# Gated cross-attention with routed experts on one core: set-up loads moved behind the first attention steps

## The chip, the core and the metric

The kernel runs on one core of a Trainium2 chip. TensorE multiplies matrices, VectorE, ScalarE and GpSimd work on tiles in SBUF (VectorE and ScalarE on PSUM too), and SyncE (SP) issues most DMAs, one after the other in the order of its program. The metric is the time of one execution in microseconds of device time; three runs were taken of the kernel before, and one further execution was profiled. In the profile L529 is line 529 of the kernel; PE is TensorE, PEld its weight loads, DVE VectorE, ACT ScalarE, POOL GpSimd, SPq the queue of SP.

## The reference

One token sequence x (2048 x 256) takes a gated cross-attention onto a context (1601 x 192), then a gated mixture of 16 experts. Cut to what matters here:

```
xn  = layernorm(x)
q   = xn @ Wq + bq;  k = ctx @ Wk + bk;  v = ctx @ Wv + bv      # 16 heads of 16
out = softmax(q k^T / 4) v                                      # all in float32
x   = x + tanh(g_xattn) * (relu(out @ W1 + b1) @ W2 + b2)       # the MLP: W1 256x512, W2 512x256
xn  = layernorm(x)
p   = softmax(xn @ Wg + bg, over tokens); each expert takes its 64 best tokens of the 2048
x   = x + tanh(g_ffn) * scatter_add(three expert layers on those tokens, weighted by p)
```

## The kernel before

**Steps.** The attention runs in 16 steps: four blocks of 512 tokens times four groups of four heads, the groups inside the block (step n is block n // 4, group n % 4). A step goes over 13 tiles of 128 keys. For each key tile and head TensorE makes the scores (L1442, into a ring of three PSUM banks), ScalarE takes the exponential into one of three probability buffers (L952), and TensorE multiplies by the values (L1427, `times_v`). Softmax needs the maximum of each row: for each step 52 chunks of row maxima are computed ahead, as a product into PSUM (TensorE, L1334 and L1339) that VectorE reduces (L1049 and L1051). They run 68 chunks ahead: one step and 16 chunks. So the preparation makes the chunks 0 to 67, and step 0 makes the last 36 of group 1 and then, from its tenth key tile on, the first 16 of group 2. The first chunk of a group waits in `row_max` of TensorE for `q_loaded` and `k_relaid` of that group. When a step's maxima are complete, VectorE makes them negative (L1061), TensorE transposes them (L1350), VectorE splits them in two parts (L1071, L1074), and SP's `put_neg` (L574) puts them as two more rows beside q; the scores of the next step wait for these.

**Split and relay.** Each projection of k or q comes in chunks: `PROJ` lists 16, chunks 0 to 3 the keys of head half 0, 4 and 6 to 8 those of half 1, 5 and 9 the q of token block 0, 10 to 15 the q of blocks 1 to 3 (even numbers half 0). ScalarE copies a chunk out of PSUM (L861), rounds it to a high part (L864), VectorE or GpSimd subtracts it to get the low part (L715 for GpSimd), and SP's `store` (L529) writes both parts to DRAM. There are six split buffers, `SPLIT`, used in turn. They lie in memory that the steps use for other things: chunks 12 and 13 in the first two probability buffers, 14 and 15 in `split_own` under the third, 10 in `att_raw` and `pv_raw`, 11 in `x2` and `cand_space`. SP reads k back in another layout, one `relay_k(g)` of four DMAs per head group (L537, L539; 1.2 MB), and q for each step with `load_q` (L560, L562; four DMAs).

**Queues.** Order on each engine is the order of the program. On SP, after `relay_k(1)` and `load_q(Step(1))`, came: the MLP's loads (`load_mlp`, eight DMAs, 1.2 MB in all: w1, b1, w2, b2, the router's weights and biases, the offsets), the zeros for `odd_sum` (2 MB, written to DRAM), the stores 6 to 9, `relay_k(2)` and `relay_k(3)`, the stores 10 and 11, `put_neg(Step(0))`, the stores 12 to 15, and then the steps' own DMAs, the first of which is `load_q` for step 2. ScalarE waited, between the last chunk of the preparation and step 0, until all of the last six stores (`stored[10]` to `stored[15]`) and the MLP's loads had landed; TensorE waited for the MLP's loads at the same place, and VectorE too, after its chunk 67: it then scaled b2 by the gate (L1173) and copied the offsets into the row ids (L1174). GpSimd adds the scaled b2 to x (16 instructions, L742) behind that. The MLP of a block runs inside the steps of the next block, so its weights are first needed in step 4; b2's sum too.

The order of TensorE's work in the preparation is the list `PROLOGUE`, which mixes the chunks of maxima with the projections that are left.

Of the kernel before, what the change touches and what calls it, by code (L numbers as in the profile page):

```python
# [28 lines left out]
T, D, C, S = 2048, 256, 192, 1601  # L29
# [11 lines left out]
QT = QB // 128  # L41
# [35 lines left out]
ON_VECTOR = [c for c in range(NPROJ) if c not in ON_GPSIMD]  # L77
SPLIT_BUFS = 6
SPREAD = 0.85


MLP_UNITS, LN_UNITS = ["w1_0", "w1_1", "w1_2", "w1_3", "w2_0", "w2_1"], ["tr0", "tr1", "lg"]
# [171 lines left out]
def flamingo(nc, const, x, ctx_t, wq, b_qk, wk, wv, bv, w1, b1, w2, b2, wg, bg, gates, ew, eb, out):  # L254
    es = ExitStack()
    with es:
# [229 lines left out]
        def _(sp):  # L486
# [127 lines left out]
            def store_logits(b):  # L614
# [19 lines left out]
            store(4)  # L634
            relay_k(1)
            load_q(Step(1))
            load_mlp()
            sp.wait_ge(zeros_ready, 1)
            sp.dma_start(odd_sum.rearrange("(p t) d -> p t d", p=128),
                         zeros[:, :].rearrange("p (o d) -> p o d", o=1).broadcast_to([128, T // 128, D])  # L640
                         ).then_inc(odd_zero, 16)
            for c in range(6, 12):
                store(c)
                if c == 9:
                    relay_k(2)
                    relay_k(3)
            put_neg(Step(0))
            for c in range(12, NPROJ):
                store(c)

            def load_experts(groups, upto):

# [8 lines left out]
            def step(s):  # L661
                if s.n0 >= 1:
                    move_attention(s.after(-1))
                if s.n0 == STEPS - 1:
                    spread_inverses(s)
                if s.n0 == STEPS - 2:
                    load_experts(0, 2)
                if s.n0 == 1:
                    for c in range(9, NPROJ):
                        sp.wait_ge(stored[c], 32)  # L670
                prev = Step(s.n0 - NG, s.r)
                if s.n0 + 2 < STEPS:
                    wait(sp, scores_ready, s.count(TILES, -TILES))
                    load_q(s.after(2))
                if s.n0 >= NG and s.g == 0:
                    spread_inverses(prev)
                if s.n0 >= 2 * NG and s.g == 0:
                    store_x2(Step(s.n0 - 2 * NG))
                    store_xn2(Step(s.n0 - 2 * NG))
                    store_logits(Step(s.n0 - 2 * NG))  # L680
                if s.n0 == STEPS - 2:
                    store_x2(prev)
                    store_xn2(prev)
                    store_logits(prev)
                    sp.wait_ge(logit_stored, 16 * (NB - 1))
                    sp.dma_start(chunk_logits, logit_scr.rearrange("e (c n) -> (e c) n", c=NC)
                                 ).then_inc(chunk_in, 16)
                if s.n0 + 1 < STEPS:
                    put_neg(s.after(1))
# [142 lines left out]
        def _(act):  # L832
# [49 lines left out]
            for what, i in [u[:2] for u in PROLOGUE if u[0] != "max" and u[2]]:  # L882
# [7 lines left out]
                        x_normal(i + 1)  # L890
                else:
                    values(i)
            for c in range(NPROJ - SPLIT_BUFS, NPROJ):
                act.wait_ge(stored[c], 32)

            act.wait_ge(mlp_in, 16 * LATE_LOADS)

            def unit(s, name):

                if name == "neg":  # L900
                    return
                b = Step(s.n0 - NG, s.r)
                ps_m = bank(s, name)
                if name.startswith("w1_"):
                    m = int(name[3])
                    wait(act, spare_filled, b.use(name) + 1)
                    cols = slice(0, QB) if s.n0 == STEPS else slice(int(name[4]) * QB // 2, (int(name[4]) + 1) * QB // 2)
                    act.activation(hidden[:, m, cols], ps_m[:, 0:cols.stop - cols.start], ACT.Relu,
                                   bias=b1_sb[:, m:m + 1]).then_inc(spare_free, 1)
                elif name.startswith("tr"):  # L910
                    wait(act, spare_filled, b.use(name) + 1)
                    act.activation(xn2_t[:, int(name[2]), :], ps_m[:, :], ACT.Copy).then_inc(spare_free, 1)
                elif name == "lg":
                    wait(act, spare_filled, b.use(name) + 1)
                    if s.n0 == STEPS:
                        for t in range(QT):
                            last = act.activation(finalists[:, TOP + t * 128:TOP + (t + 1) * 128],
                                                  ps_m[32 * t:32 * t + EX, 0:128], ACT.Identity, bias=bg_sb[:, :])
                        last.then_inc(last_logits, 1)
                    for t in range(QT):  # L920
                        at = b.block(scale=QB) + t * 128
                        last = act.activation(logits[:, at:at + 128], ps_m[32 * t:32 * t + EX, 0:128], ACT.Identity,
                                              bias=bg_sb[:, :])
                    last.then_inc(spare_free, 1)
# [5 lines left out]
            def pv_copy(s):  # L930

                wait(act, pv_done, s.count(KT, KT))
                if s.n0 >= 2:
                    wait(act, att_moved[s.g % 2], s.halves(ATT_DMAS))
                    wait(act, den_moved[s.g % 2], s.halves(16))
                act.activation(pv_raw[:, s.g % 2, :], ps_v[:, :], ACT.Copy).then_inc(pv_out, 1)

            def step(s):
# [3 lines left out]
                for kt in range(KT):  # L942
                    keys = 128 if kt < KT - 1 else KLAST
                    for h in range(HG):
                        if h == 2:
                            for name in units.get(kt, []):
                                unit(s, name)
                        j = HG * kt + h
                        wait(act, scores_ready, s.count(TILES, j + 1))
                        if h == 0 and s.n0 * KT + kt >= 3:  # L950
                            wait(act, pv_done, s.count(KT, kt - 2))
                        act.activation(probs(s, kt)[0:keys, h, :], score_bank(s, j)[0:keys, :], ACT.Exp,  # L952
                                       scale=SCALE).then_inc(exp_done, 1)
                    if kt == 0 and s.n0 >= 1:
# [29 lines left out]
        def _(dve):  # L984
# [155 lines left out]
            def between(s, kt):  # L1140

                prev = Step(s.n0 - NG, s.r)
                if s.n0 >= NG and s.g == 0 and kt == 2:
                    denominators(prev)
                if s.n0 >= NG:
# [18 lines left out]
            for at, (_, i) in enumerate(u for u in PROLOGUE if u[0] == "max"):  # L1164
# [3 lines left out]
                if i == ACH + 3:  # L1168
                    for j in range(2):
                        neg_to_parts(Step(0), j)  # L1170
            dve.wait_ge(mlp_in, 16 * LATE_LOADS)
            dve.wait_ge(gates_ready, 1)
            dve.tensor_scalar(b2_sb[:, :], b2_sb[:, :], gate[:, 0:1], None, ALU.mult).then_inc(b2_scaled, 1)  # L1173
            dve.tensor_copy(last_id, off[:, 3:3 + QT])  # L1174
            run_steps(dve, step)

            def top_rounds(values, places, src, done):
# [91 lines left out]
        def _(pe):  # L1269
# [82 lines left out]
            def unit(s, name):  # L1352
# [8 lines left out]
                if name.startswith("w1_"):  # L1361
                    m, n = int(name[3]), int(name[4])
                    if m == 0 and n == 0:
                        pe.wait_ge(att_scaled, b.block(1, 2))
                    for k in range(2):
                        last = pe.matmul(ps_m[:, 0:QB // 2], w1_sb[:, k, m * 128:(m + 1) * 128],  # L1366
# [138 lines left out]
                        transpose_neg(Step(0))  # L1505
            pe.wait_ge(proj_free, NPROJ + KT)
            pe.wait_ge(ones_in, 32 * NG)
            pe.wait_ge(mlp_in, 16 * LATE_LOADS)
            run_steps(pe, step)

            last, past = Step(STEPS - 1), Step(STEPS)
# [157 lines left out]
```

## Time and profile before

| | us |
|---|---|
| median of three runs | 808.49 (805.53 to 809.09) |
| the profiled execution, its own time | 807.96 |
| its span, first to last instruction | 806.2 |
| TensorE busy in the span | 713.8 (89%) |
| VectorE busy | 605.2 (75%) |
| ScalarE busy | 519.1 (64%) |
| GpSimd busy | 107.4 (13%) |

All times in the timelines count from the start of the span. The difference between the profiled execution's own time and its span, 1.8 us, lies around the span. A busy share is a mean over stages that are bound by different things, so the stage of the change has to be read by itself.

### The profile page before, as it was taken

The numbers are of one execution on the slowest core, as the hardware profiler recorded it, in microseconds if no ns is written. First come the engines' busy times: TensorE is split into PE (matmuls) and PEld (weight loads), VectorE is DVE, ScalarE is ACT, GpSimd is POOL, SyncE is SP. The second block draws the span as 40 slices with busy tenths as digits, with TensorE's granted clock in tenths as the row PEclk, the third lists the DMA queues.
The fourth block names the chain that finished last, engine by engine and source line by source line (L and its number), as shares of the span: only waits on it lengthen the run. The fifth ranks groups of instructions, "written<-read, shape, count | busy, mean of one in ns | idle before, by whom it ended". The sixth has DMA issues, their size and how long they took to land.

```text
span 806.2 us, 12238 instructions
## 1 busy us (share of the span) xinstructions
PE 713.8 (89%) x4482; PEld 317.4 (39%) x4482; DVE 605.2 (75%) x1171; ACT 519.1 (64%) x1033; POOL 107.4 (13%) x114
## 2 busy tenths in 40 slices
PE   7999659999999999999999999999999999836950
PEld 4734223333333433444334444433445322434520
DVE  2268729999999988999898989989778975366320
ACT  3526128888787788777888877788776889430200
POOL 0222330000000100003010000111000301343560
PEclk9979759999999999999999999999999999977995
DMA  5788830100001010001031010003010631692235
GB/s 153 214 139 257 175 115 2 28 2 27 6 24 30 28 28 2 28 2 28 9 102 28 2 28 2 28 2 109 2 28 2 213 107 28 207 299 62 37 31 110
DMA packets 42776, 54.86 MB, mean 68 GB/s; under 512 B 7066, under 2 KB 33707, under 8 KB 42332
## 3 DMA queue, kind: packets, MB, share of 16 engines
q1 hardware_dynamic: 39052, 47.97, 21.2%
q0 software_dynamic: 2576, 5.25, 3.5%
q10 hardware_dynamic: 1088, 0.85, 0.5%
q8 instruction: 36, 0.59, 0.3%
q14 instruction: 24, 0.20, 0.1%
HBM read 35.36 MB, written 18.24 MB: 66 GB/s over the span
## 4 chain that ended last, share of the span: by engine, by line
PE 78%; DVE 6%; ACT 6%; DMA 4%; issue 2%; SPq 2%; POOL 0%; ACTq 0%; POOLq 0%
PE ps_v L1427 24%; PE ps_s L1442 15%; PE ps_a L1334 15%; PE ps_s L1285 4%; PE ps_a L1371 3%; PE ps_a L1366 3%; PE ps_s L1580 3%; DVE cmax L1049 3%; ACT region L952 2%; PE ps_a L1339 2%; PE ps_s L1308 1%; ACT split_own L952 1%; DMA q_scr<-split_own 1%; PE ps_s L1273 1%; DMA ctx_sb<-in_ctx_t 1%
## 5 line engine op out<-in xcount | busy, mean ns | idle before, releaser
L1049 DVE TENSOR_REDUCE cmax<-ps_a 128x1 f32<-128x512 f32 x768 | 483.4, 683 | 83.0 <-PE ps_a L1334 78.6
L952 ACT ACTIVATE region<-ps_s 128x512 f32<-128x512 f32 (+1 forms) x543 | 289.6, 602 | 94.5 <-PE ps_s L1442 71.8
L1442 PE MATMUL ps_s<-rows 50*128 50x512 f32 (+1 forms) x807 | 290.5, 448 | 24.4 <-ACT region L952 14.9
L1334 PE MATMUL ps_a<-rows 48*128 48x512 f32 x768 | 274.7, 452 | 4.0 <-DVE cmax L1049 3.2
L1442 PEld LDWEIGHTS ps_s<-rows 50*128 50x128 f32 (+1 forms) x807 | 129.4, 184 | 137.4 <-ACT region L952 86.8
L1334 PEld LDWEIGHTS ps_a<-rows 48*128 48x128 f32 x768 | 125.1, 189 | 133.4 <-DVE cmax L1049 110.9
L952 ACT ACTIVATE split_own<-ps_s 128x512 f32<-128x512 f32 (+1 forms) x264 | 142.4, 601 | 38.0 <-PE ps_s L1442 36.7
L1427 PE MATMUL ps_v<-region 128*17 128x512 f32 (+1 forms) x1112 | 149.7, 611 | 2.2 <-ACT region L952 1.4
L1427 PE MATMUL ps_v<-split_own,region 128*17 128x512 f32 (+1 forms) x552 | 72.6, 598 | 0.8 <-ACT split_own L952 0.8
L756 POOL TENSOR_TENSOR xn_t<-split_own,att_raw 128x512 f32<-128x512 f32 (+1 forms) x8 | 10.1, 1283 | 264.6 <-DMA split_own<-inv_scr 264.6
L1273 PE MATMUL ps_s<-zeros 128*128 128x256 f32 x96 | 26.3, 438 | 16.0 <-DVE finalists L1189 14.1
L761 POOL TENSOR_SCALAR std<-moments 128x4 f32<-128x4 f32 x3 | 0.7, 232 | 275.4 <-DVE moments L1001 275.4
L1427 PEld LDWEIGHTS ps_v<-region 128*17 128x17 f32 (+1 forms) x1112 | 18.6, 96 | 46.2 <-issue 30.7
L1051 DVE TENSOR_REDUCE cmax<-ps_a 128x4 f32<-128x264 f32 x64 | 25.3, 427 | 6.0 <-PE ps_a L1339 4.6
L1339 PEld LDWEIGHTS ps_a<-rows 48*128 48x128 f32 x256 | 27.4, 192 | 4.4 <-DVE cmax L1051 3.5
L1273 PEld LDWEIGHTS ps_s<-zeros 128*128 128x128 f32 x96 | 21.0, 223 | 20.2 <-issue 14.4
L1366 PE MATMUL ps_a<-xn_t,w_sb 128*128 128x256 f32 x96 | 27.1, 405 | 1.7 <-DVE cmax L1049 1.7
L1371 PE MATMUL ps_a<-w_sb,xn_t 128*128 128x128 f32 x192 | 27.8, 288 | 0.8 <-DVE cmax L1049 0.7
L979 ACT ACTIVATE xn_t<-ps_s,eb_sb 128x256 f32<-128x256 f32 x16 | 7.6, 473 | 32.4 <-PE ps_s L1580 32.4
L1339 PE MATMUL ps_a<-rows 48*128 48x66 f32 x256 | 28.3, 265 | 0.0
L1580 PE MATMUL ps_s<-region,xn_t 128*64 128x256 f32 x192 | 27.1, 407 | 0.0
L1371 PEld LDWEIGHTS ps_a<-w_sb,xn_t 128*128 128x128 f32 x192 | 23.2, 191 | 9.2 <-issue 5.4
(152 smaller groups left out, 490.6 us busy)
## 6 DMA issues: line engine op xcount, KB each, us to landing
region<-in_ew SPq DMA_DIRECT2D x10, 1024.0 KB, 11.1
rows<-q_scr SPq DMA_DIRECT2D x32, 128.0 KB, 2.8
rows<-k_scr SPq DMA_DIRECT2D x6, 400.5 KB, 10.3
rows<-q_scr SPq DMA_DIRECT2D x32, 64.0 KB, 2.8
odd_sum<-zeros SPq DMA_DIRECT2D x1, 2048.0 KB, 13.7
out<-x SPq DMA_DIRECT2D x4, 512.0 KB, 6.2
out<-odd_sum POOLq DMA_DIRECT2D x1, 2048.0 KB, 13.0
att_raw<-pv_raw SPq DMA_DIRECT2D x60, 32.0 KB, 2.0
```

The costliest lines, as they stand in the source:

```text
L952: act.activation(probs(s, kt)[0:keys, h, :], score_bank(s, j)[0:keys, :], ACT.Exp, scale=SCALE).then_inc(exp_done, 1)
L1049: dve.reduce_max(into[:, h % 2, h // 2, t, c:c + 1], bank, AX.X).then_inc(a_free, 1)
L1051: dve.reduce_max(into[:, h - HG, :, t - 1:t + 1, WIDE].rearrange("p a t -> p t a"), bank[:, 0:2 * PG * REST].rearrange("p (t a n) -> p t a ...
L1273: pe.matmul(ps_s[:, 0, 0:D], zeros[:, 0:128], zeros[:, :], start=True, stop=True)
L1285: last = pe.matmul(ps_s[:, fill % RING, 0:n], w[0:rows, k, m * 128:(m + 1) * 128], src[0:rows, k, c0:c0 + n], start=k == 0, stop=k == 1)
L1334: last = pe.matmul(bank, scores_of(q_rows[s.g][rows, h // 2, t * 128:(t + 1) * 128]), scores_of(k_rows[s.g][rows, h // 2, c * 512:(c + 1) ...
L1339: last = pe.matmul(bank[:, at * REST:(at + 1) * REST], scores_of(q_rows[s.g][rows, a, tile * 128:(tile + 1) * 128]), scores_of(k_rows[s.g] ...
L1366: last = pe.matmul(ps_m[:, 0:QB // 2], w1_sb[:, k, m * 128:(m + 1) * 128], att_t[:, k, n * QB // 2:(n + 1) * QB // 2], start=k == 0, stop= ...
L1371: last = pe.matmul(ps_m[:, 0:128], hidden[:, k, t * 128:(t + 1) * 128], w2_sb[:, k, d * 128:(d + 1) * 128], start=k == 0, stop=k == 3)
L1427: last = pe.matmul(ps_v[32 * h:32 * h + DH + 1, :], v_cols[s.g][0:keys, kt, h, :], probs(s, kt)[0:keys, h, :], start=kt == 0, stop=kt == K ...
L1442: pe.matmul(score_bank(s, j)[0:keys, :], scores_of(k_rows[s.g][rows, h // 2, kt * 128:kt * 128 + keys]), scores_of(q_rows[s.g][rows, h // ...
L1580: last = pe.matmul(ps_l[a % 3][h * TOP:(h + 1) * TOP, 0:D], h_in[:, a, k, h * TOP:(h + 1) * TOP], w_exp[:, l, 2 * a + h, k, :], start=k == ...
```

## The change

`load_mlp` and the zeros move from ahead of the stores to the first two steps of SP's program: the MLP's loads to step 0 (ahead of `load_q` for step 2), the zeros to step 1 (behind the attention moves, ahead of `load_q` for step 3). `relay_k(2)` and `relay_k(3)` move behind all stores. `put_neg(Step(0))` now stands ahead of the last two stores, 14 and 15, rather than ahead of the last four. ScalarE's one block of waits ahead of step 0 is taken apart: it waits for a store ahead of the first exponential that writes where that store reads (12 at key tile 0, 13 at key tile 1, 14 and 15 at key tile 2, and 10 and 11 at the first copy of values). The waits of ScalarE and TensorE for the MLP's loads move to the first W1 unit; VectorE's wait, the scaling of b2 and the copy of the ids move to the first key tile of step 2.

```diff
@@ -77,6 +77,7 @@
 ON_VECTOR = [c for c in range(NPROJ) if c not in ON_GPSIMD]
 SPLIT_BUFS = 6
 SPREAD = 0.85
+SPLITS_IN = {"probs0": [12], "probs1": [13], "probs2": [14, 15], "pv_raw": [10, 11]}
 
 
 MLP_UNITS, LN_UNITS = ["w1_0", "w1_1", "w1_2", "w1_3", "w2_0", "w2_1"], ["tr0", "tr1", "lg"]
@@ -634,19 +635,20 @@
             store(4)
             relay_k(1)
             load_q(Step(1))
-            load_mlp()
-            sp.wait_ge(zeros_ready, 1)
-            sp.dma_start(odd_sum.rearrange("(p t) d -> p t d", p=128),
-                         zeros[:, :].rearrange("p (o d) -> p o d", o=1).broadcast_to([128, T // 128, D])
-                         ).then_inc(odd_zero, 16)
-            for c in range(6, 12):
+            for c in range(6, NPROJ - 2):
                 store(c)
-                if c == 9:
-                    relay_k(2)
-                    relay_k(3)
             put_neg(Step(0))
-            for c in range(12, NPROJ):
+            for c in range(NPROJ - 2, NPROJ):
                 store(c)
+            relay_k(2)
+            relay_k(3)
+
+            def zero_odd():
+
+                sp.wait_ge(zeros_ready, 1)
+                sp.dma_start(odd_sum.rearrange("(p t) d -> p t d", p=128),
+                             zeros[:, :].rearrange("p (o d) -> p o d", o=1).broadcast_to([128, T // 128, D])
+                             ).then_inc(odd_zero, 16)
 
             def load_experts(groups, upto):
 
@@ -665,7 +667,10 @@
                     spread_inverses(s)
                 if s.n0 == STEPS - 2:
                     load_experts(0, 2)
+                if s.n0 == 0:
+                    load_mlp()
                 if s.n0 == 1:
+                    zero_odd()
                     for c in range(9, NPROJ):
                         sp.wait_ge(stored[c], 32)
                 prev = Step(s.n0 - NG, s.r)
@@ -890,11 +895,6 @@
                         x_normal(i + 1)
                 else:
                     values(i)
-            for c in range(NPROJ - SPLIT_BUFS, NPROJ):
-                act.wait_ge(stored[c], 32)
-
-            act.wait_ge(mlp_in, 16 * LATE_LOADS)
-
             def unit(s, name):
 
                 if name == "neg":
@@ -903,6 +903,8 @@
                 ps_m = bank(s, name)
                 if name.startswith("w1_"):
                     m = int(name[3])
+                    if m == 0:
+                        act.wait_ge(mlp_in, 16 * LATE_LOADS)
                     wait(act, spare_filled, b.use(name) + 1)
                     cols = slice(0, QB) if s.n0 == STEPS else slice(int(name[4]) * QB // 2, (int(name[4]) + 1) * QB // 2)
                     act.activation(hidden[:, m, cols], ps_m[:, 0:cols.stop - cols.start], ACT.Relu,
@@ -930,6 +932,9 @@
             def pv_copy(s):
 
                 wait(act, pv_done, s.count(KT, KT))
+                if s.n0 == 0:
+                    for c in SPLITS_IN["pv_raw"]:
+                        act.wait_ge(stored[c], 32)
                 if s.n0 >= 2:
                     wait(act, att_moved[s.g % 2], s.halves(ATT_DMAS))
                     wait(act, den_moved[s.g % 2], s.halves(16))
@@ -949,6 +954,9 @@
                         wait(act, scores_ready, s.count(TILES, j + 1))
                         if h == 0 and s.n0 * KT + kt >= 3:
                             wait(act, pv_done, s.count(KT, kt - 2))
+                        if h == 0 and s.n0 == 0 and kt < len(prob_slots):
+                            for c in SPLITS_IN[f"probs{kt}"]:
+                                act.wait_ge(stored[c], 32)
                         act.activation(probs(s, kt)[0:keys, h, :], score_bank(s, j)[0:keys, :], ACT.Exp,
                                        scale=SCALE).then_inc(exp_done, 1)
                     if kt == 0 and s.n0 >= 1:
@@ -1140,6 +1148,11 @@
             def between(s, kt):
 
                 prev = Step(s.n0 - NG, s.r)
+                if s.n0 == 2 and kt == 0:
+                    dve.wait_ge(mlp_in, 16 * LATE_LOADS)
+                    dve.wait_ge(gates_ready, 1)
+                    dve.tensor_scalar(b2_sb[:, :], b2_sb[:, :], gate[:, 0:1], None, ALU.mult).then_inc(b2_scaled, 1)
+                    dve.tensor_copy(last_id, off[:, 3:3 + QT])
                 if s.n0 >= NG and s.g == 0 and kt == 2:
                     denominators(prev)
                 if s.n0 >= NG:
@@ -1168,10 +1181,6 @@
                 if i == ACH + 3:
                     for j in range(2):
                         neg_to_parts(Step(0), j)
-            dve.wait_ge(mlp_in, 16 * LATE_LOADS)
-            dve.wait_ge(gates_ready, 1)
-            dve.tensor_scalar(b2_sb[:, :], b2_sb[:, :], gate[:, 0:1], None, ALU.mult).then_inc(b2_scaled, 1)
-            dve.tensor_copy(last_id, off[:, 3:3 + QT])
             run_steps(dve, step)
 
             def top_rounds(values, places, src, done):
@@ -1361,6 +1370,7 @@
                 if name.startswith("w1_"):
                     m, n = int(name[3]), int(name[4])
                     if m == 0 and n == 0:
+                        pe.wait_ge(mlp_in, 16 * LATE_LOADS)
                         pe.wait_ge(att_scaled, b.block(1, 2))
                     for k in range(2):
                         last = pe.matmul(ps_m[:, 0:QB // 2], w1_sb[:, k, m * 128:(m + 1) * 128],
@@ -1505,7 +1515,6 @@
                         transpose_neg(Step(0))
             pe.wait_ge(proj_free, NPROJ + KT)
             pe.wait_ge(ones_in, 32 * NG)
-            pe.wait_ge(mlp_in, 16 * LATE_LOADS)
             run_steps(pe, step)
 
             last, past = Step(STEPS - 1), Step(STEPS)
```

## Rows read from the trace of the kernel before

**Rows 1.** The page, part 2: 40 equal slices of 20.2 us.
```profile
PEclk9979759999999999999999999999999999977995
DMA  5788830100001010001031010003010631692235
```

**Rows 2.** Waits, 40 to 115 us: who waited for whom, us in total, times, longest.
```profile
ACT region L952 <- DMA q_scr<-split_own: 21.3, 1, 21.3
...
PE ps_s L1442 <- DMA rows<-neg_parts: 6.3, 1, 6.3
```

**Rows 3.** Timeline of TensorE: start, length, what; idle time before it and its releaser.
```profile
89.81 5.57 PE L1334 MATMUL ps_a<-rows 48*128 48x512 f32 x9 [0.56 <-DVE cmax L1049]
...
111.98 0.79 PE L1442 MATMUL ps_s<-rows 50*128 50x512 f32 x1 [8.71 <-ACT region L952]
...
116.51 1.22 PE L1442 MATMUL ps_s<-rows 50*128 50x512 f32 x2
...
136.32 0.61 PE L1334 MATMUL ps_a<-rows 48*128 48x512 f32 x2
...
146.42 0.40 PE L1442 MATMUL ps_s<-rows 50*128 50x512 f32 x1
...
170.19 0.61 PE L1334 MATMUL ps_a<-rows 48*128 48x512 f32 x2
```

**Rows 4.** Timeline of ScalarE, around its first exponentials.
```profile
111.33 4.04 ACT L952 ACTIVATE region<-ps_s 128x512 f32<-128x512 f32 x8 [21.35 <-DMA q_scr<-split_own]
```

**Rows 5.** Busy per stretch: length, PE PEld DVE ACT POOL, PEclk, DMA share, GB/s.
```profile
91.00:92.00 1.00, 1.00 (x2) 0.56 (x2) 1.00 (x2) 0.00 (x0) 0.32 (x1) 0.52 1.32 192
...
96.00:99.00 3.00, 0.00 (x0) 0.00 (x0) 0.67 (x3) 0.00 (x0) 2.33 (x4) 0.50 0.53 204
...
121.00:122.00 1.00, 1.00 (x8) 0.77 (x4) 0.79 (x2) 0.82 (x2) 0.00 (x0) 0.62 0.00 0
```

**Rows 6.** Timeline of SP's queue: start and length of the issues.
```profile
49.25 0.43 SPq L562 DMA_DIRECT2D rows<-q_scr  x1
...
56.45 0.80 SPq L517 DMA_DIRECT2D eb_sb<-in_eb  x1
...
78.66 0.34 SPq L537 DMA_DIRECT2D rows<-k_scr  x1
...
82.51 0.42 SPq L539 DMA_DIRECT2D rows<-k_scr  x1
...
88.48 2.72 SPq L574 DMA_DIRECT2D rows<-neg_parts  x4
```

**Rows 7.** DMA issues (78.66, 82.51, 49.25, 56.45, 57.30; others whole span): KB, us to landing.
```profile
rows<-k_scr SPq DMA_DIRECT2D x1, 200.2 KB, 5.0
...
rows<-k_scr SPq DMA_DIRECT2D x1, 400.5 KB, 13.4
...
rows<-q_scr SPq DMA_DIRECT2D x1, 64.0 KB, 13.2
...
eb_sb<-in_eb SPq DMA_DIRECT2D x1, 12.0 KB, 9.8
...
odd_sum<-zeros SPq DMA_DIRECT2D x1, 2048.0 KB, 13.7
...
DMA to landing us min/median/max: 2.5/2.9/13.4
...
rows<-q_scr SPq DMA_DIRECT2D x32, 64.0 KB, 2.8
```

**Rows 8.** Timelines of VectorE and GpSimd at the end of the preparation.
```profile
89.06 7.27 DVE L1049 TENSOR_REDUCE cmax<-ps_a 128x1 f32<-128x512 f32 x12 [0.29 <-PE ps_a L1334]
96.24 0.34 DVE L1173 TENSOR_SCALAR b_sb<-b_sb,gate 128x256 f32<-128x256 f32 x1
96.50 0.17 DVE L1174 CAST xn_id<-off 128x4 uint32<-128x4 f32 x1
...
90.06 1.26 POOL L715 TENSOR_TENSOR split_own<-split_own 128x512 f32<-128x512 f32 x1 [2.77 <-ACT split_own L864]
```

## The prediction, made before the change was run

> **What bounds the kernel now.** Read the profile in five steps. First the page's 40 slices [rows 1]: the fifth and the sixth slice (81 to 121 us) are the hole to look at, because the DMA engines are still busy there (8 and 3 tenths, then nearly nothing), TensorE's granted clock is down (7 and 5 tenths), and the sixteen steps of attention, which fill the rest, have not begun to run. Second, the list of waits between 40 and 115 us [rows 2]: ScalarE waits once for 21.3 us, for a store of q from the last split buffer, and TensorE waits 6.3 us for the rows of negated maxima. No other wait in that list between 40 and 95 us names a DMA, so the preparation up to there is paced by TensorE, VectorE and ScalarE themselves and not by what SP's queue does. Third, TensorE's timeline [rows 3]: the last maxima of the preparation end at 89.81 + 5.57 = 95.38 us, and steady work starts again at 111.98 us, after an idle time that ScalarE releases. Fourth, ScalarE's [rows 4]: its first exponential starts at 111.33 us, released by the store. So 95.38 to 111.33 is a stall on SP's queue. Fifth, SP's own timeline and the landings [rows 6, 7] say why: the relay of the second half's keys (eight DMAs, first issued at 78.66, last at 82.51) takes until 82.51 + 13.4 = 95.9 us; behind it stand the stores of q chunks 10 to 15 and the rows of maxima; and those stores run at 204 GB/s with a DMA share of 0.53 [rows 5].
>
> **What the edits remove.** *Start of step 0.* With no MLP weights, zeros or second-half relay ahead of them, stores 6 to 13 go out as ScalarE and GpSimd finish the chunks. Chunk 15 is the last one, split at 90.06 + 1.26 = 91.3 us [rows 8]; 12 and 13 come some 10 us before it, so their stores are done before put_neg(0). SP waits for VectorE at put_neg(0), which is issued as before from 88.48 to 88.48 + 2.72 = 91.2 us [rows 6]. The shortest and the median landing of such rows are 2.5 and 2.9 us, so they land at 94.1, ahead of 95.38. The longest, 13.4 us [rows 7], is that of a full queue; it would give 91.2 + 13.4 = 104.6 and leave 9.2 us of the stall. I take 2.9, because the queue in front is empty. TensorE then writes the first scores straight at 95.38, the first is done 0.79 us later (its length at the low clock [rows 3]), and ScalarE, which has been idle since the chunk that GpSimd splits last, can start at 96.2. That is 111.33 − 96.2 = **15.1 us earlier**.
>
> *ScalarE's new waits.* Key tile 0 needs store 12 and key tile 1 store 13, both early. Key tile 2 needs 14 and 15. These go out behind put_neg: 91.25, four issues of 2.72 / 4 = 0.68 us each, until 94.0; the data are 4 × 256 KB (128 partitions × 512 words) at 204 GB/s, 4 × 1.29 = 5.1 us, and with 2.5 us for the shortest landing the last is there at 91.25 + 5.1 + 2.5 = 98.9. Tile 2's first score was at 116.51 [rows 3], 15.1 earlier is 101.4. Behind a waiting exponential stand all later ones, then TensorE's ring of three score banks; but 2.5 us are spare, so this costs nothing.
>
> *Head start.* In the stall TensorE had already made three scores and two maxima, between 101.65 and 103.3. These must now be made in the running step: between nothing and 1.6 us. ScalarE needs 4.04 us for eight exponentials [rows 4], about 2 for a key tile's four, which covers most of it; I take **0.2 us**.
>
> *Second half's keys and q, late side.* The relays of groups 2 and 3 are now issued from 94.0, behind stores 14 and 15, then the eight MLP loads, then load_q for group 2. Everything is on one queue, and landings come in the order of issue. The first relay lands at the earliest 5.0 us after issue (the row of 78.66 [rows 6, 7]), 99.0, and at the latest 5.0 us after the last store, 103.9; I take the middle, 101.4, as the stores occupy half of the engines. From the first relay's landing (78.66 + 5.0 = 83.7) to the last's (95.9) there are 12.2 us, so the last is down at 113.6. The MLP loads cost what lies between the landing of the q rows ahead of them (49.25 + 13.2 = 62.4) and that of their last (56.45 + 9.8 = 66.2): 3.9 us, so 117.5. The rows of q take 2.8 us: **120.3**, with 117.9 and 122.8 as the ends; if the MLP loads took the 9.8 us of a whole landing, 126.2. They are due when TensorE comes to the first maxima of group 2, in the tenth key tile of step 0: 136.32 before [rows 3], 15.1 earlier 121.2. Cover is 0.9 us. **Cost: nothing**, but this is the thinnest cover in the change, and each microsecond beyond it costs one, as the product blocks TensorE's queue, its scores too.
>
> *Clock.* The granted clock is 1.00 until about 91 us, 0.52 in the stretch from 91 to 92, and rises again in the stretch from 121 to 122 (0.62) [rows 5], that is 1.2 instead of 2.4 GHz. It falls while TensorE still works, with pauses of at most 0.56 us named in the row of 89.81 [rows 3]; so the fall isn't made by the long hole, and step 0 will again begin at the low level. Its price is in the rows: step 1, all at the high level, took 23.8 us from its first score (146.42) to the same place in its tenth key tile (170.19) [rows 3]; step 0, put together without the hole, takes 121.2 − 95.4 = 25.8. So a low stretch costs some 2 us. I let it cost the same in both kernels, nothing in the difference; if it ends sooner, up to 2 us are to be had, but only as far as the keys have landed.
>
> The Trainium skill weighs this differently. Its page "TensorE: Matmul & The Clock Gate", section "Why this matters for your kernels", says that idle gaps between bursts of matmuls send the clock back to the lower level; by it the removal of the hole would keep the clock high. The row of 91 to 92 us, where the clock is down before the hole, speaks against it, and the measurement decides the sum; what that rule would give is a rival below.
>
> *Moved work.* Scaling b2 and copying the ids (0.34 and 0.17 us [rows 8]) stood in VectorE's idle time at 96 us and now stand in step 2, where VectorE and TensorE leave each other almost no slack: between nothing and 0.5, I take **0.4 us**. The 16 additions on GpSimd (the bias onto x) start behind it, in step 2. GpSimd beside VectorE: during the split at 90.06, twelve maxima took 7.27 us, 0.61 each [rows 8], so nothing; their reader is two steps later. The zeros go out in step 1 behind the attention moves. Their landing took 13.7 us in a full queue [rows 7]. SP's step 1 begins with the value copy of step 0, some 15 us earlier than before (about 135), five short issues end near 138.5, so even 13.7 + 2.8 us brings q of group 3 at 155.0, against 170.19 − 15.1 = 155.1. Hidden, at the worst just so. The MLP wait of TensorE and ScalarE moves to step 4, over 100 us after the landing: nothing.
>
> **Sum.** 15.1 − 0.2 − 0.4 = 14.5 us. The profiled execution took 807.96 us (span 806.2, 1.8 around it); the median of the runs, 808.49, is 0.07% above it. 807.96 − 14.5 = **793.5 us**. From the start of step 0 on the program is one chain, so what is gained there is kept. The forecast's own range is 792 to 795.5.
>
> **The rivals.**
> 1. *The clock stays high* (the rule of the Trainium skill above is its mechanism, and a different moment of the fall would do the same). Then group 2 is due at 95.4 + 23.8 = 119.2, which is 136.32 − 119.2 = 17.1 earlier than before; less 0.4, 791.3, if the rows are there. They land between 117.9 and 122.8, so 791.3 is its best and the forecast's range its worst; 790.3 to 792. For it: no long idle time is left. Against it: the fall at 91. Chance 0.15.
> 2. *A new wait takes part of the place of the old one*: group 2's rows behind the MLP loads. Late by 1.6 us (122.8) it costs 1.6, and if the clock falls again, some 2 more: 797.1. If the MLP loads take 9.8 us (one landing of theirs) for the 3.9, it is 126.2, 5 us late: 800.5. For it: a cover of 0.9 us. The Trainium skill's page "DMA: Bandwidth & Descriptors", section "Rules for kernel authors", advises to issue a DMA early and wait late; the relay does the opposite here. Against it: the landings in a row that the sum uses. Chance 0.20, 795.5 to 803.
> 3. *The start of step 0 is not freed*: put_neg or the last stores still land late, as behind a full queue. With the longest landings 104.6 and more for the start, 803 to 808. Against it: what is issued from 50 to 91 us is only stores that ScalarE's and GpSimd's pace spreads out. Chance 0.05.
> 4. *Slower*: the same queue, but relays at half their speed (24.4 us for 12.2) and MLP loads at 9.8 us for 3.9 put group 2 at 120.3 + 12.2 + 5.9 = 138.4, and a wait of 17.2 us against a gain of 14.5; with a second low stretch of the clock, 2 more, 812.7. For it: everything stands on one queue. Against it: it lands faster than that in every row shown. It decides from a landing at 121.2 + 14.5 = 135.7 on. Chance 0.03.
>
> **How the numbers follow.** Forecast 0.57. The range from 790 to 799 takes in the forecast, nearly all of rival 1 (0.14) and over half of rival 2 (0.12): 0.83. A measurement of this kernel tells about 0.5% (4.0 us) from no change, so faster is below 804.4: forecast, rivals 1 and 2 and some of 3, 0.94; same 0.03; slower 0.03.
>
> **What would show it.** ScalarE's first exponential near 96, with no wait for a q store. TensorE without a wait for the negated maxima, or one under 1 us. In the tenth key tile, some 26 us later, a wait of TensorE's maxima for the rows of q or k, or none; this is the place where the prediction is most easily wrong, by rival 2. The granted clock down at about 91 and up again 15 us earlier than the stretch of 121 to 122: if it never falls, rival 1. Steps 1 to 3 as long as before, the second 0.4 us longer. If the gain is below 10 us, look first at the landing of group 2's rows.

## The result and the profile after

The kernel after took 805.11 us in the median of its runs (797.65 to 810.46), the kernel before 808.18 beside it; the ratio is **0.9937 [0.9917, 0.9958]**. Medians keep all runs, but ratios, here and below, leave out slow ones: of the kernel after's twenty the four longest, its profiled execution among them, of q_first's six two and of q_first_loads' six one. So the change is faster, but by 3.1 us in the medians and 5.1 by the ratio (3.4 to 6.7), not by the 14.5 forecast, and 793.5 us was wrong. The runs of the kernel after spread over 13 us, and its profiled execution, 810.37 us, is the longest but one of them; that spread is half of the story. It goes with TensorE's clock: the mean granted clock of an execution is 0.952 in the shortest run and 0.933 in the longest.

The page of the kernel after, part 2, answers to [rows 1]:

```profile
PEclk8975977999999999999999999999999999977995
DMA  5774295310001000001031010103010630692235
```

The clock is now low in the fourth slice, 5 for 9 before (the third has 7 in both), and the DMA engines are busy in the sixth and seventh, 9 and 5 for 3 and 0. The list of waits, 40 to 140 us (who waited for whom, us, times, longest), answers to [rows 2]:

```profile
PE ps_a L1343 <- DMA rows<-q_scr: 7.0, 1, 7.0
...
ACT split_own L960 <- DMA q_scr<-split_own: 2.2, 1, 2.2
```

The two old waits are gone. In their place TensorE's maxima wait 7.0 us for the rows of q. TensorE's timeline (start, length, what, idle time before it) has the places of [rows 3]:

```profile
51.35 0.54 PE L1343 MATMUL ps_a<-rows 48*128 48x512 f32 x1 [1.20 <-DVE cmax L1057]
...
97.92 5.57 PE L1343 MATMUL ps_a<-rows 48*128 48x512 f32 x9 [0.56 <-DVE cmax L1057]
...
102.80 1.12 PE L1452 MATMUL ps_s<-rows 50*128 50x512 f32 x2
...
134.35 0.79 PE L1343 MATMUL ps_a<-rows 48*128 48x512 f32 x2 [6.99 <-DMA rows<-q_scr]
```

The preparation ends at 97.92 + 5.57 = 103.49 us, 8.1 later than before; the first score follows without a gap; TensorE comes to group 2's first maxima at 134.35 − 6.99 = 127.36 and waits. ScalarE's timeline, for [rows 4]:

```profile
103.60 4.04 ACT L960 ACTIVATE region<-ps_s 128x512 f32<-128x512 f32 x8 [5.50 <-PE ps_s L1452]
...
109.81 1.57 ACT L960 ACTIVATE split_own<-ps_s 128x512 f32<-128x512 f32 x3 [2.17 <-DMA q_scr<-split_own]
```

Its first exponential is released by a score, no longer by a store. The busy time by stretch (length, PE, PEld, DVE, ACT, POOL, granted clock, DMA share, GB/s) answers to [rows 5]:

```profile
51.00:57.00 6.00, 5.64 (x11) 2.01 (x11) 3.74 (x7) 2.94 (x6) 2.48 (x5) 0.56 1.04 114
...
69.00:75.00 6.00, 6.00 (x13) 2.42 (x12) 2.53 (x5) 1.32 (x2) 1.26 (x1) 0.50 0.32 97
...
81.00:87.00 6.00, 6.00 (x17) 2.03 (x17) 5.41 (x9) 3.15 (x7) 1.27 (x1) 1.00 0.32 88
```

From 51.7 to 79.0 us the clock was at its lower level, 1.2 GHz, with TensorE busy all the while. In the later part of step 0:

```profile
118.00:121.00 3.00, 3.00 (x24) 0.88 (x24) 3.00 (x6) 2.44 (x6) 0.00 (x0) 1.00 0.91 107
...
130.00:133.00 3.00, 0.00 (x0) 0.00 (x0) 0.00 (x0) 0.00 (x0) 0.00 (x0) 0.53 0.87 159
133.00:136.00 3.00, 1.65 (x9) 0.90 (x13) 0.75 (x2) 0.39 (x1) 0.00 (x0) 0.50 0.02 4
```

Here the wait has emptied every engine, and the clock has fallen again. SP's issues, for [rows 6]:

```profile
96.59 3.15 SPq L575 DMA_DIRECT2D rows<-neg_parts  x4
99.79 3.38 SPq L530 DMA_DIRECT2D q_scr<-split_own  x4
103.33 1.37 SPq L538 DMA_DIRECT2D rows<-k_scr  x1
...
108.64 0.42 SPq L540 DMA_DIRECT2D rows<-k_scr  x1
...
111.51 6.51 SPq L516 DMA_DIRECT2D wg_sb<-in_wg  x1
...
121.47 0.42 SPq L518 DMA_DIRECT2D eb_sb<-in_eb  x1
...
123.84 2.69 SPq L563 DMA_DIRECT2D rows<-q_scr  x1
```

and the landings of the issues of 103.33, 108.64, 121.47, 123.84 and of the zeros, for [rows 7]:

```profile
rows<-k_scr SPq DMA_DIRECT2D x1, 200.2 KB, 7.8
...
rows<-k_scr SPq DMA_DIRECT2D x1, 400.5 KB, 19.6
...
eb_sb<-in_eb SPq DMA_DIRECT2D x1, 12.0 KB, 11.7
...
rows<-q_scr SPq DMA_DIRECT2D x1, 64.0 KB, 10.5
...
odd_sum<-zeros SPq DMA_DIRECT2D x1, 2048.0 KB, 8.5
```

The relays land from 103.33 + 7.8 = 111.1 to 108.64 + 19.6 = 128.2, the MLP's last at 133.2, q's last at 134.3, which is when TensorE goes on. VectorE's timeline has the moved scaling ([rows 8]) and the moment when the maxima of step 1, and of step 2, are complete:

```profile
127.68 0.22 DVE L1069 TENSOR_REDUCE negmax<-cmax 128x16 f32<-128x64 f32 x1
171.19 0.22 DVE L1069 TENSOR_REDUCE negmax<-cmax 128x16 f32<-128x64 f32 x1
184.21 0.35 DVE L1154 TENSOR_SCALAR b_sb<-b_sb,gate 128x256 f32<-128x256 f32 x1
205.06 0.22 DVE L1069 TENSOR_REDUCE negmax<-cmax 128x16 f32<-128x64 f32 x1
```

The same two moments before:

```profile
137.01 0.22 DVE L1061 TENSOR_REDUCE negmax<-cmax 128x16 f32<-128x64 f32 x1
170.88 0.22 DVE L1061 TENSOR_REDUCE negmax<-cmax 128x16 f32<-128x64 f32 x1
```

So at 127.68 the kernel after leads by 9.3 us, and at 171.19 it is 0.3 us behind: in its profiled execution the whole gain is gone by the second step. The rest of its span's excess (808.0 against 806.2) is a low stretch of the clock in step 4 of this execution (0.69 from 254 to 258 us); the kernel run again did not have it.

**The bill.** By the prediction group 2's tile was due at 121.2, and from there to the next completed maxima the kernel before took 170.88 − 136.32 = 34.6 us: 155.8. It came at 171.19, 15.4 later: 6.2 because the preparation ended late (127.36 for 121.2), 7.0 for the wait, and 36.8 for 34.6 afterwards, 2.3, for the clock that fell in the wait (these make 15.5; the 0.1 is rounding). This is the bill of one long execution; the median of the runs missed the forecast by 11.6.

### The profile page after: what moved, and what is told of

Its sections match the earlier page's. It is cut to its first block, busy times and chain, and to the rows that moved or that the text cites. A ratio compares the mean times of both kernels' runs of the same rounds, so it can differ in the third digit from the quotient of the medians.

```text
span 808.0 us, 12246 instructions
## 1 busy us (share of the span) xinstructions
PE 724.3 (90%) x4482; PEld 320.7 (40%) x4482; DVE 604.9 (75%) x1171; ACT 519.1 (64%) x1033; POOL 107.5 (13%) x114
## 4 chain that ended last, share of the span: by engine, by line
PE 76%; DVE 7%; ACT 5%; DMA 4%; SPq 3%; issue 2%; POOL 0%; POOLq 0%; ACTq 0%
PE ps_v L1437 23%; PE ps_a L1343 15%; PE ps_s L1452 14%; PE ps_s L1294 4%; PE ps_a L1381 3%; DVE cmax L1057 3%; PE ps_a L1376 3%; PE ps_s L1589 3%; ACT region L960 2%; PE ps_a L1348 2%; PE ps_s L1317 1%; PE ps_s L1282 1%; DMA rows<-q_scr 1%; ACT split_own L960 1%; DMA ctx_sb<-in_ctx_t 1%
```

## The experiments

Four questions: is the late landing of group 2 worth what its wait shows; why does the preparation end late, and did the kernel before not care; which of the moves earn anything; and what settles the clock. Each ratio is to the kernel before on the same chip.

**again** is the changed kernel unaltered.

> The changed kernel, unaltered, for a second trace and more times. Theory A (a new wait): TensorE again waits 5 to 8 us for the rows of q of group 2 in the tenth key tile of step 0, because the second half's relay and the MLP loads stand ahead of them on SP's queue. Theory B (lost cover): the end of the preparation moves from run to run with TensorE's granted clock, by up to 10 us, and the time moves with it: times between 797 and 810 us. Rival to both: no wait at the tenth key tile, and the loss lies in steps 1 to 15.

802.04 us, 0.9906 [0.9875, 0.9938]. Its trace repeats the wait:

```profile
PE ps_a L1343 <- DMA rows<-q_scr: 5.4, 1, 5.4
```

and the late preparation (first exponential at 104.80; the clock low from 50.5 to 84.6). So the wait is the kernel's own. How late the preparation ends can't be read off these two: this execution too (808.96, mean clock 0.933) was the longest of its ten, of which the shortest, 798.57, had 0.952.

**q_first**: group 2's q goes behind its own relay, ahead of group 3's relay and the MLP.

```diff
             relay_k(2)
+            load_q(Step(2))
             relay_k(3)
...
-                if s.n0 + 2 < STEPS:
+                if 0 < s.n0 and s.n0 + 2 < STEPS:
```

> The changed kernel with load_q of step 2 right behind the relay of group 2, ahead of group 3's relay and the MLP loads. Theory A: the wait at the tenth key tile is made by the order of the queue, so it goes, with the low clock behind it: 5 to 9 us below the changed kernel, about 796 us. Rival: group 2's own relay is what is late, and the wait stays within 2 us of what it was: no change in time.

795.37 us, 0.9782 [0.9731, 0.9833], 6.7 us below the median of again, and the intervals of the two ratios lie apart. The landings of the last DMA of relay 2 (issued 103.28) and of q (105.18):

```profile
rows<-k_scr SPq DMA_DIRECT2D x1, 400.5 KB, 12.3
...
rows<-q_scr SPq DMA_DIRECT2D x1, 64.0 KB, 14.0
```

q is down at 119.2, and no engine waits for rows of q or k in step 0. What the order is worth can be read free of the preparation, from ScalarE's first exponential to the complete maxima of step 2:

```profile
159.79 0.22 DVE L1070 TENSOR_REDUCE negmax<-cmax 128x16 f32<-128x64 f32 x1
```

That is 159.79 − 100.16 = 59.6 us here, and 57.3 to 58.1 in the three further traces with this order below; the kernel after needs 67.6, again 66.5 and after_late, below, 67.2. So the order on the queue is shown to cost some 7 to 10 us in these traces, the wait and the clock that falls in it.

**mlp_behind**: relay 3 stays ahead of q, only the MLP's loads go behind it.

```diff
-                if s.n0 == 0:
-                    load_mlp()
...
                     load_q(s.after(2))
+                if s.n0 == 0:
+                    load_mlp()
```

> The changed kernel with only the MLP loads moved behind load_q of step 2; group 3's relay stays ahead of it. Theory A, split into its two parts: the MLP loads held the rows of q for 4.9 us in the changed kernel's trace (128.2 to 133.2 us), so the wait of 5 to 7 us shrinks to 1 to 2.5 us and the time falls by 4 to 7 us, to about 797. Rival: the relay alone is what is late, and the MLP loads would be served beside it: a wait of 5 us or more, no change in time.

802.28 us, 0.9888 [0.985, 0.9925]. The wait in its trace is nearly gone:

```profile
132.42 0.49 PE L1343 MATMUL ps_a<-rows 48*128 48x512 f32 x2 [0.68 <-DMA rows<-q_scr]
```

The relays' first and last DMAs, issued 106.04 and 111.14, and q's last, issued 113.02:

```profile
rows<-k_scr SPq DMA_DIRECT2D x1, 200.2 KB, 7.7
...
rows<-k_scr SPq DMA_DIRECT2D x1, 400.5 KB, 19.1
...
rows<-q_scr SPq DMA_DIRECT2D x1, 64.0 KB, 19.4
```

Without the MLP's loads ahead of it, q lands 132.4 − 106.04 = 26.4 us after the first relay issue, for 134.3 − 103.33 = 31.0 in the kernel after: the MLP's loads cost 4.6 us, near the 3.9 of the sum. The relays take 130.2 − 113.7 = 16.5 us from the first landing to the last also without them. So the mis-sized term is the relay. (The wait shrank by more than 4.6 as the tile itself came 25.5 us behind the first exponential, 23.8 in the kernel after.) From the first exponential to the maxima of step 2 it takes 60.3 us, so in this trace the wait's worth is back. The time did not answer: 797 had been expected, and it could not be told from again's. The preparation of this trace ended later still (first exponential at 106.29), and the clock was low from 52 to 86; whether the other nine were like it isn't shown.

**before_late** and **after_late**: the products that keep TensorE busy ahead of the preparation's first maxima, in either kernel, 32 for 14; they cost some 8 us.

```diff
-                        stay_awake(14)
+                        stay_awake(32)
```

> The kernel before with 18 more idle matrix products of zeros on TensorE ahead of the first maxima: 8.1 us at the high clock, so the preparation ends about 8 us later. Theory B: the stall on SP's queue covers this, since the queue is what ends last: 0 to 2 us above the kernel before. Rival: the preparation sets the start of step 0 in the kernel before too: 8 us above it.

> The changed kernel with the same 18 products. Theory B: nothing covers them now: 7 to 9 us above the changed kernel, so above the kernel before with the same products or equal to it. Rival: the wait at the tenth key tile absorbs them (its end is set by the queue alone): 0 to 2 us above the changed kernel.

before_late took 809.09 us, 1.0003 [0.9971, 1.0035]: eight microseconds of preparation cost nothing that can be told from none (−2.3 to 2.8 us). ScalarE's timeline says where they went:

```profile
112.96 4.04 ACT L952 ACTIVATE region<-ps_s 128x512 f32<-128x512 f32 x8 [15.38 <-DMA q_scr<-split_own]
```

The wait for the store shrank from 21.35 [rows 4] to 15.38 us; the exponential came 1.6 us later, but the maxima of step 1 were complete at 136.96 for 137.01 and those of step 2 at 170.83 for 170.88. The stall in the kernel before covers the end of the preparation. after_late took 806.57, 0.997 [0.9938, 1.0002], 4.5 us above again. That is less than the 7 to 9 expected; its traced clock was low for 10 us only (58.4 to 68.7) and again's for 34, so this run mixes two things, and only its sign is used.

**before_again** and **before_third**: the kernel before, unaltered, one execution each.

> The kernel before, unaltered, for a second trace. Theory B: the low stretch of the clock in the preparation is as long here, in one draw or another, as in the changed kernel's traces (10 to 33 us), and the first exponential stays at 111 to 113 us all the same. Rival: the change itself lengthens the low stretch: it stays at about 10 us here.

> The kernel before, unaltered, for a third trace. Theory B: the low stretch in the preparation is 10 us or longer, and the first exponential is at 111 to 113 us either way. Theory C: it is 10 us again.

808.38 and 806.08 us. Both preparations have a short low stretch, from about 50 to 60 us, as in the first profile, and ScalarE's first exponentials lie at 111.42 and 112.46. So the stretch of 10 us came in every trace of the unaltered kernel before that there is, three.

**act_alone**: the kernel before with nothing but ScalarE's waits taken apart.

```diff
-            for c in range(NPROJ - SPLIT_BUFS, NPROJ):
-                act.wait_ge(stored[c], 32)
...
+                        if h == 0 and s.n0 == 0 and kt < len(prob_slots):
+                            for c in SPLITS_IN[f"probs{kt}"]:
+                                act.wait_ge(stored[c], 32)
```

The cut leaves out the same for stores 10 and 11 at the first copy of values.

> The kernel before with ScalarE's waits taken apart, buffer by buffer, and nothing else. Theory (by the queue's order in the trace of before): the rows of maxima still land at 101.6 us, store 12 at about 102 to 104, 13 at about 106, 14 and 15 at 109 to 111; ScalarE begins some 8 us earlier and then waits at key tiles 1 and 2, and step 0 gains 1 to 5 us. Rival: all stores land together, and nothing is gained.

803.26 us, **0.9946 [0.9919, 0.9974]**: within the intervals the same as the whole change. ScalarE still waits at key tiles 0 and 1:

```profile
107.82 2.07 ACT L956 ACTIVATE region<-ps_s 128x512 f32<-128x512 f32 x4 [6.98 <-DMA q_scr<-region]
...
111.31 2.08 ACT L956 ACTIVATE region<-ps_s 128x512 f32<-128x512 f32 x4 [1.42 <-DMA q_scr<-region]
```

But the preparation of this trace ended late, at 106.2 us, so it doesn't show how much of the stall would be left behind an early end. The loads in its preparation stand in the old order, and yet the clock was low from 52 to 86 us. So a long low stretch does not need the moved loads.

**q_first_loads**: q_first with the MLP's loads and the zeros back at their old place.

```diff
             load_q(Step(1))
+            load_mlp()
+            sp.wait_ge(zeros_ready, 1)
+            sp.dma_start(odd_sum..., zeros...).then_inc(odd_zero, 16)
...
-                if s.n0 == 0:
-                    load_mlp()
...
-                    zero_odd()
```

> q_first with the MLP loads and the zeros back at their old place, ahead of store 6, so that only the relay, the order of the q rows and the waits differ from the kernel before. What is open: the low stretch of the clock in the preparation was about 10 us in two traces of the kernel before and 23 to 35 us in four of the changed kind. If the moved loads make that stretch long (theory C), it is about 10 us here, and the times gather at 789 to 793 us. If it is a draw of the run (theory B as it stands), the times spread as those of q_first do, 790 to 804 us. Either way the loads themselves cost nothing at their old place.

795.07 us, 0.9833 [0.9778, 0.9889], against q_first's 0.9782 [0.9731, 0.9833]: moving the MLP and the zeros earns nothing that these runs can tell. Its six times fall in two groups (789.8, 790.3, 790.4, and 799.7, 800.1, 805.9); the traced one, 790.3, had a low stretch of 7 us.

**q_first_fill** and **before_fill**: TensorE multiplies zeros into a spare bank where it would idle in the preparation, at two places. Ahead of chunk 9 it waits 1.2 us for VectorE, and there the clock fell in every trace without these products; ahead of each of the last chunks it waits shorter.

```diff
+            def fill(count, n):
+                for _ in range(count):
+                    pe.matmul(ps_v[:, 0:n], zeros[:, 0:128], zeros[:, 0:n], start=True, stop=True)
...
+                    if i == 9:
+                        fill(3, D)
+                    if i >= ACH + 5:
+                        fill(1, 64)
```

> q_first with small products of zeros on TensorE in the two places where it paused for VectorE ahead of a fall of the granted clock (three ahead of chunk 9, one ahead of each chunk from 57 on). Theory B in its second half (the preparation's end now sets the start, and the clock sets the preparation's end): if the pauses make the clock fall, it stays at the high level, the preparation ends at 90 to 94 us instead of 99 to 104, and the time is 5 to 10 us below q_first, about 788. Rival: the clock falls regardless of such pauses, or the preparation's end does not matter: within 2 us of q_first.

> The kernel before with the same products of zeros. Theory B: the stall on SP's queue ends at the same time whatever the preparation does, so at most the low clock at the start of step 0 is lost or gained: 0 to 2 us below the kernel before. Rival: the kernel before has the same 5 to 10 us to gain.

q_first_fill: 793.27 us, 0.9798 [0.9747, 0.9849]; before_fill: 807.41, 0.9979 [0.9948, 1.001]. In both the clock stayed at 1.00 through the place where it otherwise fell (to 90.4 and 79.5 us). The first is 2.1 us below q_first in the medians, not the 5 to 10 expected. In the kernel before that buys nothing that can be told, because the stall takes it:

```profile
111.35 4.04 ACT L952 ACTIVATE region<-ps_s 128x512 f32<-128x512 f32 x8 [17.98 <-DMA q_scr<-split_own]
```

That is the exponential of [rows 4], 0.02 us later. The products ahead of the last chunks kept nothing up: the clock fell there none the less, and at the low level such a chunk took 1.34 us with its product.

**q_first_pause**: only the products ahead of chunk 9.

> q_first with only the three products of zeros ahead of chunk 9, not those ahead of the last chunks, which took 1.3 us each at the low clock. Theory B: the clock stays high over that pause, the preparation ends at 87 to 90 us, and the time is 2 to 5 us below q_first_fill's, 787 to 791 us. Rival: group 2's rows are what ends last again, and the time stays at 793.

**789.01 us (785.39 to 793.51), 0.9773 [0.9739, 0.9806]**, the fastest of all. TensorE's timeline at the pause and at the end of the preparation:

```profile
48.38 1.56 PE L1283 MATMUL ps_v<-zeros 128*128 128x256 f32 x6
...
85.29 5.57 PE L1349 MATMUL ps_a<-rows 48*128 48x512 f32 x9 [0.56 <-DVE cmax L1058]
90.17 1.11 PE L1458 MATMUL ps_s<-rows 50*128 50x512 f32 x2
```

and the stretches at 51, 72 and 87 us:

```profile
51.00:54.00 3.00, 2.92 (x10) 1.15 (x9) 2.71 (x5) 1.33 (x3) 1.25 (x3) 1.00 0.84 113
...
72.00:75.00 3.00, 3.00 (x11) 1.06 (x10) 2.80 (x6) 0.98 (x2) 1.27 (x1) 1.00 0.52 203
...
87.00:90.00 3.00, 2.91 (x5) 1.42 (x5) 3.00 (x7) 0.00 (x0) 0.00 (x0) 0.50 0.28 51
```

The preparation ends at 90.86 us for 103.49, and the clock stays high from the pause to 87.0 us. All six runs lie at or below 793.51, where four of q_first's six lie above; but the intervals of the two ratios overlap, so the size of this step, 6.4 us in the medians, is less certain than that of the queue's order.

## Why the prediction was wrong, step by step

**Failed: "Second half's keys and q, late side. Cost: nothing".** The due time held in kind: from ScalarE's first exponential to the tile the kernel after took 127.36 − 103.60 = 23.8 us, the sum 25.0. The landing did not. From the first relay issue to the last q row the sum has 120.3 − 94.0 = 26.3 us, and 31.0 passed: to the first landing 7.8 (7.4), to the relay's last 17.1 (12.2), to the MLP's last 4.9 (3.9, where the two landings that the sum names are 3.8 apart), to q's last 1.2 (2.8). The term that was mis-sized is the relay: 12.2 us had been read while it ran beside the preparation [rows 6, 7], and in step 0 the same eight DMAs took 17.1, 16.9 in again and 16.5 in mlp_behind. Rival 2's wait happened, 7.0 us for its 5 at the most, but not for the reason that it priced, MLP loads of 9.8 us: these took 4.9. A relay slower than its row was in rival 4, which had 24.4 us for it and a slower kernel. q_first undoes the wait and brings 6.7 us in the medians.

The Trainium skill, "DMA: Bandwidth & Descriptors", section "Rules for kernel authors", advises to issue a transfer early and to wait for it late. That agrees with q_first, where the issue alone was put earlier; the prediction cited it for the rival and gave the row of the faster relay the word.

**Failed: the start of the sum, "from 95.38".** The end of the preparation was read off one profile and taken as a fixed point of both kernels. It is not one. Without products in the pause ahead of chunk 9 the traces have low stretches of the clock from 7 to 34 us in it, and the preparation is the longer the longer they last: from the first maxima behind that pause to its end it takes 41.0 us with no low stretch there (q_first_pause), 45.3 with 10 us (before), 50.9 with 24 (q_first), 52.1 with 27 (after) and 54.9 with 34 (again, mlp_behind and act_alone alike). First exponentials of the kernels without the stall lie between 95.1 (q_first_loads) and 106.3 (mlp_behind). The kernel before can't show this in its time, because its stall ends at 111 to 113 us whatever the preparation does (before_late, before_fill). What the stall had covered is what the sum promised as gain: of 15.1 us, 7.4 were no longer there in the profiled execution (103.60 for 96.2). None of the rivals had this mechanism; q_first_pause takes the low stretch away and starts its exponentials at 90.97 for q_first's 100.16; in the medians that is 6.4 us, in the ratios it can't be told apart from q_first.

**Right: the stall itself.** The wait for the store at the first exponential and the wait for the negated maxima are gone, and the first score stands directly behind the last maxima. act_alone gains as much with the first of these edits alone; but its trace still has 8.4 us of waits for stores, behind a late preparation, so that it removes the stall is not shown.

**Right in part: ScalarE's new waits.** Key tile 2 had 2.5 us to spare by the sum and waited 2.2. That this cost anything is not shown: q_first has the same 2.2, and the way to the tenth tile is not longer than forecast.

**Right: the clock falls without the hole.** At the end of the preparation of the kernel after it fell with TensorE at work (1.00 from 96 to 99 us, 0.50 from 100 to 103), so rival 1 did not happen. That it falls again, at 130 us in the new wait, was in rival 2 at some 2 us and not in the sum; it costs 2.3. The Trainium skill, "TensorE: Matmul & The Clock Gate", section "Why this matters for your kernels", says that idle gaps between bursts send the clock back to the lower level; the stretch from 130 to 133 us (0.53, TensorE idle) agrees, and the end of the preparation shows a fall with no pause named there over 0.56 us.

**Missed, small: the 0.4 us for b2.** From 171.34 to 205.20 in again, with the scaling in it, step 2 takes 33.86 us, and 204.74 − 170.88 = 33.86 before: nothing. GpSimd and the zeros cost nothing, as forecast.

Still open: what decides how long the low stretch lasts. The draw is different in traces of one preparation (10 us in three traces of the kernel before, 34 in act_alone, which has its order of loads; 27 and 34 in the kernel after, 10 in after_late), and whether the change makes a long draw likelier these runs can't say. Open too is why the relay is slower in step 0: the DMA share is near 1 there as before, but at 107 to 158 GB/s (112 to 127 us) for 158 to 202 (79 to 91 us before).

## What to carry to other kernels

A stall hides the variation of the work ahead of it: before its whole length is booked as gain, ask how late that work can end, and delay or hasten it by some microseconds in the old kernel to see whether the time answers. Where a transfer is moved from a covered place to one with under a microsecond to spare, put what is needed first ahead on the queue, since the landing time read beside other work need not hold. Run the smallest edit by itself: here the waits taken apart (act_alone) gave as much as the whole rearrangement did until its queue was put in order.

## What the runs showed of the chip that was not expected

- In or just behind a pause of 1.2 us of TensorE, ahead of chunk 9, the granted clock went to 0.50 in all eleven traces without products in that pause and stayed there for 7 to 34 us, with TensorE busy 26.95 us of 27 (52 to 79 us in the kernel after). In before_late and after_late the pause comes 8 us later, and the fall some 7 (57.5 and 58.4 us). With three small products in the pause the clock stayed at 1.00 there in all three traces.
- The same eight relay DMAs, 2.4 MB, needed 17.2 us from the first issue to the last landing beside the preparation (78.66 to 95.9) and 24.9 in step 0 (103.33 to 128.2), the DMA engines busy in both.
- SP's issue of the load of wg, the sixth of the MLP's, took 6.51 us (8.20 in mlp_behind) behind the eight relay DMAs and five of the MLP's; in the kernel before it took 0.82, behind as many DMAs but half the relay's bytes. So an issue can hold SP itself up for microseconds; what it waited for, the traces don't say.
